# The order in which VectorE's scans and products with C write their waits, in a feed-forward, Mamba scan, feed-forward kernel

## The chip, the cores and the metric

The kernel runs on one core of a Trainium2 chip. The metric is the device time of one execution in microseconds, lower is better. Before the change three runs gave 792.10, 792.11 and 793.19 us, a median of 792.11 us. One more execution was taken by the hardware profiler; its span, from its first to its last instruction, is 788.1 us.

## The reference

```python
x = x + 0.5 * ffn(layernorm(x))      # 2048 tokens x 512 channels
x = x + ssm(layernorm(x))
x = x + 0.5 * ffn(layernorm(x))

def ffn(x):                          # w1, w2: 1408 x 512, w3: 512 x 1408, quantised to -1, 0, 1
    return (sigmoid(x @ w1.T) * (x @ w2.T)) @ w3.T

def ssm(x):                          # rank 128, 16 states a channel
    dt_raw, b, c = split(x @ W_x.T)
    dt = softplus(dt_raw @ W_dt.T + b_dt)
    # for each channel d and state n, along the tokens t:
    #   h[t] = exp(dt[t] * a[n]) * h[t-1] + dt[t] * b[n, t] * x[t]
    #   y[t] = sum over n of h[t] * c[n, t]
    return y + x * D
```

## The kernel before

Channels lie on the 128 partitions in four blocks (`KD`), tokens along the free dimension in eight chunks (`NC`) of 256 (`TC`). Each engine has a program of its own, and the engines meet only through semaphores. The middle part of the kernel goes chunk by chunk, and in a chunk state by state: 8 x 16 = 128 steps, numbered g. Work of both feed-forwards of neighbouring chunks is put between the steps by four written-out tables (`AT_PE`, `AT_ACT`, `AT_DVE`, `AT_POOL`), so every engine's order is fixed and the same in each chunk but the first and the last.

One step g = 16c + n on its engines:

- ScalarE computes `decay` = exp(dt * a) for two channel blocks at a time (`decays`, L727, into PSUM) and adds 1 to `decay_done` for each pair of blocks. It waits until VectorE has scanned what the buffer held before.
- GpSimd multiplies u = dt * x by the row b (`times_b`, L1104, "shared<-u,b_row") into one of four `dbx` buffers and adds 1 to `dbx_done`. Once a product with C is there it issues an accumulating DMA for it (`add_prod`, L1117) that sums into y or the residual.
- VectorE scans pair 0 (two scans, L911), then pair 1 (two scans, L911) into `states` in PSUM, adding 1 to `scan_done` with each scan. Then `times_c` (L922) multiplies all four blocks by the row c into one of seven `prod` buffers (`prod_done`), and `save_state` (L927) copies the last column of `states` to `last_state` (`state_saved`), except in the last chunk. Between these, VectorE does the feed-forwards' gates (`hidden`, L881), residuals (L888) and the layer norms' centring and scaling (L865, L869).
- TensorE (all matmuls under L402) does the up and down products ("work") and the layer norms' statistics ("stat").
- SyncE loads the rows b and c, four states at a time, into two buffers each (`b_loaded`, `c_loaded`).

The lines that the change touches are the waits of `scans` (L903 `dbx_done`, L904 `decay_done`, L906 `prod_done`, L908 `state_saved`) and of `times_c` (L918 `c_loaded`, L920 the accumulating DMA that last read the `prod` buffer, L921 `scan_done`). A Python call `dve.wait_ge` writes a wait; several of them stand ahead of one vector instruction. In the trace a wait can appear in two places: on the vector instruction, or as an instruction of VectorE's sequencer of its own (operation EVENT_SEMAPHORE, engine "DVEq"), which stands under the line of a wait.

Of the kernel before, what the change touches and what calls it, by code (L numbers as in the profile page):

```python
# [23 lines left out]
KD, KH = D // P, H // P  # L24
# [67 lines left out]
def macaron(nc, xT, w_xT, w_dtT, b_dt, a_log, d_param, w1T, w2T, w3T, outT):  # L92
    ctx = ExitStack()
    with ctx:
# [8 lines left out]
        def sem(name):  # L103
            return ctx.enter_context(nc.semaphore(name))
# [81 lines left out]
        first_dbx = sem("first_dbx")  # L186
# [25 lines left out]
        c_loaded = [sem("c_rows_even_loaded"), sem("c_rows_odd_loaded")]  # L212
# [5 lines left out]
        decay_done = sem("decay_done")  # L218
        dbx_done, scan_done = sem("dbx_done"), sem("scan_done")
# [27 lines left out]
        def added(c, n):  # L247

            return (odd_added if n % 2 else even_added)[c % 2], 16 * (NS // 2 * (c // 2) + n // 2 + 1)

        def prod_of(c, n):
            return prod[:, (NS * c + n) % PROD_RING, :, :]
# [18 lines left out]
        def first(c):  # L271
            return isinstance(c, int) and c == 0

        def last(c):
            return isinstance(c, int) and c == NC - 1
# [9 lines left out]
        def bcast(row):  # L285

            return row.unsqueeze(1).to_broadcast([P, KD, TC])
# [574 lines left out]
        def _(dve):  # L862
# [37 lines left out]

            def scans(c, n, pair):
                g = NS * c + n
                dve.wait_ge(first_dbx if g == 0 and pair == 0 else dbx_done, g + 1)  # L903
                dve.wait_ge(decay_done, 2 * g + pair + 1)  # L904
                if pair == 0 and last(c) and n > 0:
                    dve.wait_ge(prod_done, g)  # L906
                elif pair == 0 and g > 0:
                    dve.wait_ge(state_saved, g)  # L908
                for k in range(2 * pair, 2 * pair + 2):
                    state = 0.0 if first(c) else last_state[:, n, k:k + 1]  # L910
                    nc.vector.tensor_tensor_scan(out=states[:, k, :], data0=decay[pair][:, k % 2, :],  # L911
                                                 data1=dbx[:, g % DBX_RING, k, :], initial=state,
                                                 op0=ALU.mult, op1=ALU.add).then_inc(scan_done, 1)

            def times_c(c, n):
                g = NS * c + n
                group = g // ROWS
                dve.wait_ge(c_loaded[group % 2], 16 * (group // 2 + 1))  # L918
                if g >= PROD_RING:
                    dve.wait_ge(*added((g - PROD_RING) // NS, (g - PROD_RING) % NS))  # L920
                dve.wait_ge(scan_done, KD * (g + 1))  # L921
                nc.vector.tensor_tensor(prod_of(c, n), states[:, :, :], bcast(c_row[:, group % 2, n % ROWS, :]),  # L922
                                        ALU.mult).then_inc(prod_done, 1)

# [113 lines left out]
            def scan_chunk(c, par):  # L1038
                for s in range(NS):
                    beside_scan(c, par, 10 * s)  # L1040
                    scans(c, s, 0)
                    beside_scan(c, par, 10 * s + 1)
                    scans(c, s, 1)
                    beside_scan(c, par, 10 * s + 2)
                    times_c(c, s)
                    if not last(c):
                        save_state(c, s)
                    beside_scan(c, par, 10 * s + 3)
# [176 lines left out]
```

## Time and profile before

| what | value |
|---|---|
| median of three runs | 792.11 us |
| span of the profiled execution | 788.1 us |
| TensorE matmul busy | 644.3 us (82%) |
| VectorE busy | 662.6 us (84%) |
| ScalarE busy | 530.6 us (67%) |
| GpSimd busy | 604.7 us (77%) |
| VectorE busy in a middle chunk, 411 to 494 us | 78.27 of 83.00 us |

The profile tells the span of the profiled execution; the time outside it is known only as the difference to the runs' median, 792.11 - 788.1 = 4.0 us. The stages are: weights, their quantisation and the first feed-forward passes up to about 84.6 us; the eight chunks of scans from 84.6 to 739.6 us; the last feed-forward pass after that. Sequencer instructions (the waits) are not counted as busy. An operation of VectorE is shown by its start and its duration, and neighbours that wait for nothing overlap a little: the next one starts 0.08 to 0.09 us before the end of the one before it.

### The profile page before, as it was taken

The page shows a single profiled execution, that of the slowest core. Times are in us where ns is not written, and L with a number is a line of the kernel's source. Part 1 is how long each engine was busy: PE and PEld are TensorE (multiplying, and loading weights), DVE is VectorE, ACT ScalarE, POOL GpSimd, SP SyncE. Part 2 cuts the span into 40 slices and gives each one's busy share as a digit, 9 for nine tenths or more (in the row PEclk, how much of TensorE's full clock was granted, in tenths as well). Part 3 has the DMA queues.
Part 4 walks back from the last instruction along what each step waited for, and adds up shares of the span by engine and source line. Part 5 has one row for each costly group of instructions (what it writes and reads, how often), then busy time and mean ns, then how long its engine had stood idle before and what let it go on. Part 6 is the DMA issues. An engine that isn't in the chain of part 4 may idle for free.

```text
span 788.1 us, 13737 instructions
## 1 busy us (share of the span) xinstructions
PE 644.3 (82%) x4852; PEld 525.4 (67%) x4852; DVE 662.6 (84%) x1053; ACT 530.6 (67%) x1137; POOL 604.7 (77%) x479
## 2 busy tenths in 40 slices
PE   4697785579889988998899889988899887357878
PEld 3576663267668776886688767876787766245767
DVE  3872799689998999899989999899889987899721
ACT  5776665667686777766795779576867784556431
POOL 0081898589898998899889899799889978689512
PEclk9999998679999999999999999999999999578989
DMA  9500579668875897498668776788758875876000
GB/s 360 165 1 3 165 164 199 168 141 177 187 180 129 180 208 184 103 204 194 151 139 204 164 166 167 173 168 195 179 135 172 184 175 124 186 170 127 27 1 27
DMA packets 42437, 121.06 MB, mean 154 GB/s; under 512 B 5888, under 2 KB 14848, under 8 KB 42368
## 3 DMA queue, kind: packets, MB, share of 16 engines
q0 software_dynamic: 18864, 68.69, 45.9%
q1 hardware_dynamic: 23504, 51.49, 20.1%
q8 instruction: 38, 0.62, 0.3%
q14 instruction: 31, 0.25, 0.1%
HBM read 47.03 MB, written 4.46 MB: 65 GB/s over the span
## 4 chain that ended last, share of the span: by engine, by line
DVE 32%; PE 32%; issue 13%; ACT 13%; POOL 7%; DMA 2%; DVEq 1%; ACTq 0%; POOLq 0%
PE work L402 23%; DVE states L911 19%; PE stat L402 7%; DVE shared L922 7%; POOL hid_lo L1088 4%; ACT decay L727 3%; POOL shared L1104 2%; DMA shared<-shared 2%; DVE hid L881 2%; ACT L656 1%; PE decay L402 1%; ACT dt L715 1%; ACT q L745 1%; ACT L715 1%; ACT L659 1%
## 5 line engine op out<-in xcount | busy, mean ns | idle before, releaser
L402 PE MATMUL work<-x_hi,q 128*128 128x256 f16 x1408 | 328.0, 281 | 47.5 <-DVE hid L881 20.4
L1104 POOL TENSOR_TENSOR shared<-u,b_row 128x1024 f32<-128x1024 f32 x127 | 345.0, 2735 | 0.5
L402 PE MATMUL work<-x_lo,q 128*128 128x256 f16 x1408 | 326.9, 281 | 0.0
L911 DVE TENSOR_TENSOR_SCAN states<-decay,last_state,shared 128x256 f32<-128x256 f32 x448 | 303.7, 738 | 10.0 <-ACT decay L727 2.4
L727 ACT ACTIVATE decay<-dt,a_neg 128x256 f32<-128x256 f32 x512 | 220.2, 466 | 98.3 <-DVE states L911 97.5
L402 PEld LDWEIGHTS work<-x_hi,q 128*128 128x128 f16 x1408 | 142.3, 101 | 83.0 <-DVE hid L881 32.7
L1088 POOL TENSOR_TENSOR hid_lo<-hid,hid_hi 128x256 f16<-128x256 f32 x176 | 139.9, 1015 | 73.3 <-ACT hid_hi L690 73.1
L402 PE MATMUL work<-hid_hi,q 128*128 128x256 f16 x693 | 155.0, 274 | 14.8 <-POOL hid_lo L1088 7.8
L1117 POOL DMA_DIRECT2D shared<-shared x124 | 133.5, 1077 | 36.9 <-DVE shared L922 21.7
L922 DVE TENSOR_TENSOR shared<-states,c_row 128x1024 f32<-128x1024 f32 x128 | 155.5, 1215 | 5.8 <-issue 0.2
L402 PEld LDWEIGHTS work<-x_lo,q 128*128 128x128 f16 x1408 | 142.0, 101 | 21.8 <-issue 1.4
L402 PE MATMUL work<-hid_lo,q 128*128 128x256 f16 x693 | 155.0, 274 | 0.0
L682 ACT ACTIVATE tanh<-work 128x256 f32<-128x256 f32 x176 | 63.8, 373 | 73.7 <-PE work L402 63.3
L881 DVE SCALAR_TENSOR_TENSOR hid<-tanh,work 128x256 f32<-128x256 f32 x176 | 71.1, 409 | 28.2 <-ACT tanh L682 27.8
L402 PEld LDWEIGHTS work<-hid_hi,q 128*128 128x128 f16 x693 | 68.0, 98 | 30.4 <-issue 12.6
L402 PEld LDWEIGHTS work<-hid_lo,q 128*128 128x128 f16 x693 | 68.0, 98 | 9.6
L690 ACT ACTIVATE hid_hi<-hid 128x256 f16<-128x256 f32 x176 | 67.0, 409 | 4.1 <-DVE hid L881 4.0
L402 PE MATMUL stat<-square,mean_w 128*128 128x256 f32 x182 | 51.3, 425 | 16.7 <-ACT square L647 11.1
L1082 POOL TENSOR_TENSOR x_lo<-centred,x_hi 128x1024 f16<-128x1024 f32 x14 | 30.0, 2143 | 34.6 <-ACT x_hi L675 34.6
L402 PE MATMUL stat<-shared,mean_w 128*128 128x256 f32 x120 | 34.3, 435 | 25.7 <-DVE shared L888 14.5
L402 PEld LDWEIGHTS stat<-square,mean_w 128*128 128x128 f32 x182 | 35.9, 210 | 26.6 <-ACT square L647 13.9
L402 PEld LDWEIGHTS stat<-shared,mean_w 128*128 128x128 f32 x120 | 24.2, 213 | 31.6 <-DVE shared L888 16.7
(102 smaller groups left out, 569.5 us busy)
## 6 DMA issues: line engine op xcount, KB each, us to landing
shared<-shared POOLq DMA_DIRECT2D x131, 512.0 KB, 6.2
b_row<-bc_dram SPq DMA_DIRECT2D x32, 512.0 KB, 5.1
c_row<-bc_dram SPq DMA_DIRECT2D x32, 512.0 KB, 5.2
x_in<-xT SPq DMA_DIRECT2D x8, 512.0 KB, 6.2
outT<-shared SPq DMA_DIRECT2D x7, 512.0 KB, 3.2
shared<-w1T SPq DMA_DIRECT2D x4, 704.0 KB, 7.3
shared<-w2T SPq DMA_DIRECT2D x4, 704.0 KB, 11.8
shared<-w3T SPq DMA_DIRECT2D x3, 768.0 KB, 13.5
```

The lines of the kernel that those rows point to most:

```text
L402: return nc.tensor.matmul(out, lhsT, rhs, start=start, stop=stop)
L682: nc.scalar.activation(tanh[:, h % 3, :], bank_of(which, h)[:, 0, :], ACT.Tanh, scale=0.5 / X_SCALE).then_inc(tanh_done, 1)
L690: nc.scalar.activation(hid_hi[:, h, :], hid[:, hid_slot(which, h), :], ACT.Copy).then_inc(hi_done, 1)
L715: nc.scalar.activation(dt[:, par, m, :], bank[:, m % 2, :], ACT.Softplus, bias=bdt[:, m:m + 1]).then_inc(z_read, 1)
L727: ins = nc.scalar.activation(decay[pair][:, j, :], dt[:, par, k, :], ACT.Exp, scale=a_neg[:, k, n:n + 1])
L881: nc.vector.scalar_tensor_tensor(out=hid[:, hid_slot(which, h), :], in0=tanh[:, h % 3, :], scalar=1.0, in1=bank_of(which, h)[:, 1, :], op0 ...
L911: nc.vector.tensor_tensor_scan(out=states[:, k, :], data0=decay[pair][:, k % 2, :], data1=dbx[:, g % DBX_RING, k, :], initial=state, op0=A ...
L922: nc.vector.tensor_tensor(prod_of(c, n), states[:, :, :], bcast(c_row[:, group % 2, n % ROWS, :]), ALU.mult).then_inc(prod_done, 1)
L1082: nc.gpsimd.tensor_tensor(x_lo[:, which, :, :], centred[i][:, :, :], x_hi[:, which, :, :], ALU.subtract).then_inc(ln_lo[i], 1)
L1088: nc.gpsimd.tensor_tensor(hid_lo[:, h, :], hid[:, hid_slot(which, h), :], hid_hi[:, h, :], ALU.subtract).then_inc(lo_done, 1)
L1104: nc.gpsimd.tensor_tensor(dbx[:, g % DBX_RING, :, :], u[:, par, :, :], bcast(b_row[:, group % 2, n % ROWS, :]), ALU.mult).then_inc(dbx_don ...
L1117: nc.gpsimd.dma_start(total, prod_of(c, n), accum_op=ALU.add).then_inc(added(c, n)[0], 16)
```

## The change

In `scans` and in `times_c` the order of the waits is turned around: `scans` now writes the wait for the saved state (or, in the last chunk, for the last product) first, then that for the decay, then that for dbx; `times_c` writes the wait for the scans first and that for the row of C last. Which semaphores are waited for, and for which values, stays the same, as do all operations and their order.

```diff
             def scans(c, n, pair):
                 g = NS * c + n
-                dve.wait_ge(first_dbx if g == 0 and pair == 0 else dbx_done, g + 1)
-                dve.wait_ge(decay_done, 2 * g + pair + 1)
                 if pair == 0 and last(c) and n > 0:
                     dve.wait_ge(prod_done, g)
                 elif pair == 0 and g > 0:
                     dve.wait_ge(state_saved, g)
+                dve.wait_ge(decay_done, 2 * g + pair + 1)
+                dve.wait_ge(first_dbx if g == 0 and pair == 0 else dbx_done, g + 1)
                 for k in range(2 * pair, 2 * pair + 2):
...
             def times_c(c, n):
                 g = NS * c + n
                 group = g // ROWS
-                dve.wait_ge(c_loaded[group % 2], 16 * (group // 2 + 1))
+                dve.wait_ge(scan_done, KD * (g + 1))
                 if g >= PROD_RING:
                     dve.wait_ge(*added((g - PROD_RING) // NS, (g - PROD_RING) % NS))
-                dve.wait_ge(scan_done, KD * (g + 1))
+                dve.wait_ge(c_loaded[group % 2], 16 * (group // 2 + 1))
                 nc.vector.tensor_tensor(prod_of(c, n), states[:, :, :], bcast(c_row[:, group % 2, n % ROWS, :]),
```

## Rows read from the trace of the kernel before

**Rows 1.** The page: busy time of engines, and the chain's shares by engine and line.
```profile
PE 644.3 (82%) x4852; PEld 525.4 (67%) x4852; DVE 662.6 (84%) x1053; ACT 530.6 (67%) x1137; POOL 604.7 (77%) x479
...
DVE 32%; PE 32%; issue 13%; ACT 13%; POOL 7%; DMA 2%; DVEq 1%; ACTq 0%; POOLq 0%
PE work L402 23%; DVE states L911 19%; PE stat L402 7%; DVE shared L922 7%; POOL hid_lo L1088 4%; ACT decay L727 3%; POOL shared L1104 2%; DMA shared<-shared 2%; DVE hid L881 2%; ACT L656 1%; PE decay L402 1%; ACT dt L715 1%; ACT q L745 1%; ACT L715 1%; ACT L659 1%
```

**Rows 2.** Stage table: stretch in us, each engine's busy time (instructions), clock, DMA share.
```profile
84.60:161.70 77.10, 46.24 (x288) 34.07 (x286) 68.48 (x113) 50.96 (x112) 63.30 (x46) 0.84 0.70 161
...
411.00:494.00 83.00, 74.71 (x595) 61.84 (x593) 78.27 (x129) 61.85 (x138) 74.92 (x60) 1.00 0.76 172
...
660.00:738.50 78.50, 49.20 (x339) 38.68 (x337) 68.84 (x97) 38.78 (x90) 64.57 (x46) 0.76 0.66 141
```

**Rows 3.** Timeline of VectorE in a middle chunk: start, duration in us, operation.
```profile
466.81 1.22 DVE L922 TENSOR_TENSOR shared<-states,c_row 128x1024 f32<-128x1024 f32 x1
467.95 0.15 DVE L927 COPY last_state<-states 128x4 f32<-128x4 f32 x1
468.24 1.40 DVE L911 TENSOR_TENSOR_SCAN states<-decay,last_state,shared 128x256 f32<-128x256 f32 x2
```

**Rows 4.** Chain of work that ended last, same stretch: start, duration in us, what.
```profile
464.00 2.69 DVE states L911 x4
466.69 0.03 issue
466.72 0.05 DVEq L921
466.76 0.04 issue
466.81 1.22 DVE shared L922
468.03 0.08 DVE last_state L927
468.11 0.03 issue
468.14 0.05 DVEq L908
468.19 0.04 issue
...
471.27 0.02 issue
471.29 0.87 ACT decay L727 x2
```

**Rows 5.** VectorE's waits as sequencer instructions, by line: count, duration in ns min/median/max.
```profile
L904 DVEq EVENT_SEMAPHORE  x129: 21/21/21, 84.5 to 735.7; - x129
...
L906 DVEq EVENT_SEMAPHORE  x15: 49/50/50, 671.1 to 735.5; - x15
...
L908 DVEq EVENT_SEMAPHORE  x112: 49/50/1098, 88.9 to 666.4; - x112
...
L921 DVEq EVENT_SEMAPHORE  x128: 21/50/50, 87.2 to 738.3; - x128
```

**Rows 6.** Timeline of VectorE ahead of the scans: operations that wait for the one before.
```profile
26.98 0.75 DVE L952 TENSOR_SCALAR q<-shared,thr 128x1024 f16<-128x1024 f32 x1
27.76 1.28 DVE L954 SCALAR_TENSOR_TENSOR q<-shared,thr,q 128x1024 f16<-128x1024 f32 x1
```

**Rows 7.** Timeline of VectorE: the first and the last of 99 such gaps.
```profile
89.68 1.84 DVE L911 TENSOR_TENSOR_SCAN states<-decay,shared 128x256 f32<-128x256 f32 x3
91.62 1.23 DVE L922 TENSOR_TENSOR shared<-states,c_row 128x1024 f32<-128x1024 f32 x1
...
736.90 1.38 DVE L911 TENSOR_TENSOR_SCAN states<-decay,last_state,shared 128x256 f32<-128x256 f32 x2
738.41 1.23 DVE L922 TENSOR_TENSOR shared<-states,c_row 128x1024 f32<-128x1024 f32 x1
```

**Rows 8.** Chain of work: the last of the 39 such gaps that lie on it.
```profile
706.43 1.29 DVE states L911 x2
707.72 0.03 issue
707.75 0.05 DVEq L921
707.80 0.04 issue
707.84 0.09 DVE shared L922
```

**Rows 9.** Who VectorE waited for, whole span: total us, times, longest.
```profile
DVE hid L881 <- ACT tanh L682: 27.8, 28, 4.2
...
DVE states L911 <- ACT decay L727: 5.9, 7, 1.6
```

**Rows 10.** Groups on GpSimd, 415.2 to 498.3 us: busy us, mean ns, idle before.
```profile
L1104 POOL TENSOR_TENSOR shared<-u,b_row 128x1024 f32<-128x1024 f32 x17 | 45.0, 2649 | 0.1
```

**Rows 11.** Timeline of GpSimd: its products at three durations.
```profile
582.76 2.34 POOL L1104 TENSOR_TENSOR shared<-u,b_row 128x1024 f32<-128x1024 f32 x1
...
585.66 2.64 POOL L1104 TENSOR_TENSOR shared<-u,b_row 128x1024 f32<-128x1024 f32 x1
...
588.58 2.96 POOL L1104 TENSOR_TENSOR shared<-u,b_row 128x1024 f32<-128x1024 f32 x1
```

## The prediction, made before the changed kernel was run

> **What bounds the kernel now.** I read the page's busy shares and chain first, then the stage table, then VectorE's timeline beside the chain of the same stretch, and last VectorE's waits. The page shows no engine that is full: VectorE 84%, TensorE 82%, GpSimd 77%, and a chain that ended last of which VectorE and TensorE hold 32% each, ScalarE 13%, GpSimd 7%, and 13% "issue" [rows 1]. The stage table shows that this is a mean over unlike stages. In a middle chunk VectorE is busy 78.27 of 83.00 us, TensorE 74.71 and GpSimd 74.92 [rows 2]: VectorE is the fullest, but the chain runs back and forth between the engines. In the first and the last chunk it is busy 68.48 of 77.10 and 68.84 of 78.50 us [rows 2]. So a saving on VectorE counts only where the chain is on VectorE, and even there only until another path, nearly as long, takes over.
>
> **Where the waits stand today.** Within a step VectorE has two places where an operation needs the one just before it: the product with C (L922) needs the last scan, and the next step's first scan (L911) needs the saved state (L927), or in the last chunk the product. In VectorE's timeline the four scans end at 466.69 us by the chain and the product starts at 466.81, a gap of 0.12; the copy ends at 467.95 + 0.15 = 468.10 and the next scan starts at 468.24, a gap of 0.14 as these rounded rows have it [rows 3, 4]. The chain says what such a gap consists of: 0.03 us, then a sequencer instruction of 0.05 us at the line of the wait, L921 or L908, then another 0.04 us until the operation starts [rows 4]. The table of those sequencer instructions tells which waits are written as instructions of their own. They stand at L904 (129), L906 (15), L908 (112) and L921 (128) [rows 5], which is always the line of the wait written last. 112 + 15 + 1 is one for each of the 128 first pairs of scans, the other 128 at L904 are the second pairs, and 128 at L921 are the products. None stands at L903 or L918, the waits written first. So the wait written first rides on the vector instruction itself, and the others are folded into one sequencer instruction ahead of it. One of 21 ns goes with a single remaining wait, one of 50 ns with two: that reading fits L904, where one remains, and the first seven products, which have no DMA to wait for.
>
> **What a riding wait costs.** Ahead of the scans there are operations whose only wait, for the operation just before them, rides on them: L952 ends at 26.98 + 0.75 = 27.73 us, L954 starts at 27.76, a gap of 0.03 [rows 6]. On ScalarE, the decay L727, released by the scans, starts 0.02 us after the chain leaves them [rows 4]. So the price of such a dependence goes from 0.13 us to 0.03 us, 0.10 us less. The two ends for a scan that writes PSUM, for which no row shows a riding wait from its neighbour: 0.12 saved (all of the gap) and nothing. I take 0.10, since the chain splits the gap and 0.09 of it is sequencer instruction and dispatch, which go.
>
> **The change part by part.**
>
> - *Scans, first pair.* Riding now: dbx. Riding after: the saved state (or the product in the last chunk). Its sequencer instruction would hold decay and dbx, both usually long there, and can be done while the copy runs.
> - *Scans, second pair.* Riding after: the decay, instead of dbx. This helps only where the decay comes last, some of the 7 waits of 5.9 us in all for the decay [rows 9], at under 0.1 us each. I count nothing.
> - *Product with C.* Riding now: the row of C. Riding after: the scans. The sequencer instruction would hold the DMA of seven steps ago and the row of C.
> - *What gets worse.* Where dbx or the row of C comes last, it moves from the 0.03 us place to the 0.13 us place. No wait of VectorE's scans or products for GpSimd or a DMA is among those listed for them; the only one listed is for the decay [rows 9]. Cost nothing; without that cover it would be 0.10 us each time. The order of all operations stays, and what is queued behind a waiting one on VectorE is the same as before. No DMA and no queue is moved.
>
> How often is the dependence the wait that ends last? Where a gate, residual or norm stands between the two operations, it covers the gap, since the sequencer instruction is done behind its back (such neighbours overlap). Going through VectorE's timeline over all scans I count 99 gaps of about 0.13 us: 17, 11, 10, 10, 10, 10, 11 and 20 in chunks 0 to 7, the first before 91.62 and the last before 738.41 us [rows 7]. 99 x 0.10 = 9.9 us less work and gap for VectorE is the most that the change can give. Of these 99 the chain of work passes through 39 (6, 6, 4, 6, 4, 6, 3 and 4 a chunk); the last is the one at 707.84 us [rows 8]. The other 60 lie beside chain pieces on TensorE, ScalarE, GpSimd or a DMA. 39 x 0.10 = 3.9 us. Since all else keeps its order and its durations, the chain of before is 3.9 us shorter afterwards, and some other chain may be the longest then. That the chunks' counts alternate between 6 and 4 though the chunks are alike shows that two paths are nearly tied; I take the smaller count, 4 a chunk for eight chunks, 32 x 0.10 = 3.2 us. Span 788.1 - 3.2 = 784.9, and with the 4.0 us outside it 788.9 us.
>
> [...] What the rows show is a neighbour that waits for nothing starting 0.08 us before the end (466.81 + 1.22 against 467.95), a riding wait at 0.03 after it, a separate one at 0.13 after it [rows 3, 6]. [...]
>
> **The rivals.**
>
> 1. *Nothing measurable.* Either the end of a scan into PSUM sets the gap whatever the wait's place is (792.1, chance 0.04), or another path is within 1.5 us of the chain, so that the 3.9 us are swallowed by TensorE (74.71 of 83.00 us) or GpSimd [rows 2]. For it: the chain is on VectorE only 32% [rows 1]. Against it: those gaps' 0.09 us is named as sequencer and dispatch [rows 4]. Time of this second form: 790.6 to 792.1, chance 0.12.
> 2. *The edit doesn't do what it says.* Which wait rides might be chosen by something other than the written order. Against it: four lines and 384 instructions follow one rule [rows 5]. Time 792.1. Chance 0.02.
> 3. *More than the chain shows.* If ScalarE and GpSimd, which also wait for VectorE, start earlier and their paths are shortened alike, up to all 99 gaps count: 5 to 9.9 us, 782.2 to 787.1. Chance 0.10.
> 4. *Slower, by GpSimd.* Its products take 2.34, 2.64 or 2.96 us, in steps of 0.31 [rows 11], mean 2.649 in a middle chunk of 17 [rows 10]; closer packing on VectorE might push them up such steps. GpSimd has 83.00 - 74.92 = 8.1 us left in a chunk, so it becomes the bound when its products grow by 8.1 / 17 = 0.48 us on average. At two steps, 17 x 0.62 = 10.5 us, it is 2.4 us over, and six middle chunks give 792.1 + 14 = 806 us. One step costs no more than its share of the chain: 127 x 0.31 = 39 us of which 2% of 788 us of chain to 345 us of busy time, 0.046, is 1.8 us, and the time is still 790.7. Against it: VectorE is closed up by only 1.0 us of 83 in a chunk. Chance of over 0.2% slower 0.05, of ending within 0.2% 0.02.
>
> **How the numbers follow.** The forecast case (1.6 to 5 us gained, 787.1 to 790.5) has 0.65. About 0.2%, 1.6 us, is what a measurement of this kernel can tell from no change. Faster by more: 0.65 + 0.10 = 0.75. Same: 0.16 + 0.02 + 0.02 = 0.20. Slower: 0.05. The range reaches over the forecast case, down into the third rival (two thirds of it, to 784.5) and up through most of the first, to 792.0. What is left out is below 2 in 10. The predicted time is the likeliest case's, 788.9.
>
> **What would show it.** In the changed trace the scans' sequencer instructions should all stand at the line of the wait for dbx, those of the products at the line of the wait for the row of C; the gap from scan to product and from copy to scan should be 0.03 us, and VectorE's operations should keep their durations. It would be wrong if the gaps stay at 0.13 (rival 1 or 2), if the gaps go and the chunk time stays (the path step fails, rival 1), or if GpSimd's products lie over 2.65 us in a middle chunk (rival 4).

## The result, and the profile after

Five runs of the changed kernel gave 781.8 to 786.6 us, a median of 782.14 us, against 792.1 us of the kernel before (five runs, 789.7 to 793.2). The ratio over all these runs is 0.9898, 95% interval [0.9869, 0.9927]; that of the two medians alone would be 0.987. The change of about 1% is clear of noise and has the sign of the forecast, but the median lies 6.8 us below the predicted 788.9 and outside the range of 784.5 to 792.0. A second comparison beside 25 more runs of the kernel before (median 789.95) gave 784.1 and a ratio of 0.9915 [0.9888, 0.9941].

The spans fell from 788.1 to 782.6 us. First the waits as instructions of VectorE's sequencer (count, duration in ns min/median/max):

```profile
L908 DVEq EVENT_SEMAPHORE  x256: 21/21/2326, 83.3 to 729.5; - x128
...
L921 DVEq EVENT_SEMAPHORE  x128: 21/50/50, 87.1 to 729.6; - x128
```

L908 is now the wait for dbx and L921 the wait for the row of C: again only the line of the wait written last appears, and the riding ones have changed. Then VectorE's timeline at the place that [rows 3] shows, and the chain there:

```profile
463.75 0.73 DVE L911 TENSOR_TENSOR_SCAN states<-decay,last_state,shared 128x256 f32<-128x256 f32 x1
464.52 1.23 DVE L922 TENSOR_TENSOR shared<-states,c_row 128x1024 f32<-128x1024 f32 x1
465.66 0.15 DVE L927 COPY last_state<-states 128x4 f32<-128x4 f32 x1
465.85 1.40 DVE L911 TENSOR_TENSOR_SCAN states<-decay,last_state,shared 128x256 f32<-128x256 f32 x2
```

```profile
465.66 0.17 DVE last_state L927
465.83 0.02 issue
465.85 0.07 DVE states L911
```

463.75 + 0.73 = 464.48 to 464.52 and 465.66 + 0.15 = 465.81 to 465.85 are gaps of 0.04 us as rounded, where 0.12 and 0.14 stood. The trace's nanoseconds give about 35 ns at all 99 places, where 95 had 131 to 137 ns and four, products of chunk 0 that have no DMA to wait for, had 104 ns. The saving is 0.098 us at 95 places and 0.07 at four, and none of the old kind is left. The chain shows 0.02 us of "issue" and no sequencer instruction where it showed 0.03, 0.05 and 0.04 [rows 4]. The gap behind a scan into PSUM, 34 or 35 ns, is no longer than behind a copy, 34 to 36 ns.

Where the time went can be read by the first scan of each chunk in VectorE's timeline (the table below has all of them). Of the changed kernel:

```profile
329.01 0.75 DVE L911 TENSOR_TENSOR_SCAN states<-decay,last_state,shared 128x256 f32<-128x256 f32 x1
...
413.55 0.75 DVE L911 TENSOR_TENSOR_SCAN states<-decay,last_state,shared 128x256 f32<-128x256 f32 x1
...
495.92 0.75 DVE L911 TENSOR_TENSOR_SCAN states<-decay,last_state,shared 128x256 f32<-128x256 f32 x1
...
578.30 0.75 DVE L911 TENSOR_TENSOR_SCAN states<-decay,last_state,shared 128x256 f32<-128x256 f32 x1
```

Of the kernel before:

```profile
331.26 0.75 DVE L911 TENSOR_TENSOR_SCAN states<-decay,last_state,shared 128x256 f32<-128x256 f32 x1
...
415.19 0.75 DVE L911 TENSOR_TENSOR_SCAN states<-decay,last_state,shared 128x256 f32<-128x256 f32 x1
...
498.32 0.75 DVE L911 TENSOR_TENSOR_SCAN states<-decay,last_state,shared 128x256 f32<-128x256 f32 x1
```

| from first scan to first scan, us | chunk 0 | 1 | 2 | 3 | 4 | 5 | 6 |
|---|---|---|---|---|---|---|---|
| before | 77.11 | 86.43 | 83.13 | 83.93 | 83.13 | 84.60 | 84.10 |
| after | 76.01 | 86.24 | 82.37 | 84.54 | 82.37 | 82.38 | 83.62 |

What lies before the first scan went from 84.59 to 84.40 us, the last chunk with all behind it from 121.07 to 120.67. The middle chunks have the same order of work, and yet some are longer. The stage tables say why (stretch, its length, busy time of TensorE, its weight loads, VectorE, ScalarE, GpSimd, then TensorE's granted clock). Of the kernel before:

```profile
331.20:415.20 84.00, 76.45 (x596) 63.05 (x595) 78.57 (x130) 61.98 (x137) 75.03 (x61) 0.98 0.76 170
415.20:498.30 83.10, 74.81 (x596) 61.92 (x595) 78.37 (x129) 61.99 (x137) 74.88 (x61) 1.00 0.77 172
498.30:582.90 84.60, 76.48 (x595) 62.67 (x594) 78.40 (x129) 62.10 (x137) 74.74 (x61) 0.98 0.77 169
```

Of the changed kernel:

```profile
329.00:413.50 84.50, 77.41 (x594) 63.70 (x593) 78.74 (x129) 62.08 (x137) 74.76 (x61) 0.96 0.76 169
413.50:495.90 82.40, 74.87 (x596) 62.07 (x597) 78.47 (x129) 61.94 (x137) 74.92 (x61) 1.00 0.76 174
```

In the long chunks shown here TensorE was granted a lower clock for a part of the chunk (a mean of 0.50 from 369 to 372 us of the kernel before, and of 0.96 or 0.98 over such a chunk), and its busy time is up by 1.6 to 2.5 us; in the chunks at 1.00 both kernels repeat to 0.01 us. In these two profiles such a chunk costs 0.80 to 2.2 us more. How much of it falls where differs between executions of one kernel: chunk 0 of the changed kernel had a mean of 0.81 in this profile and 0.86 in its second, chunk 1 had 0.95 and 0.92, and chunk 3 had 0.96 in both. The total moves too: the means of its five runs go from 0.924 (786.6 us) to 0.943 (782.1 us). A middle chunk at a mean of 1.00, called undisturbed below, is therefore the sharper measure; only chunks 2 to 5 are compared, since chunks 0, 1 and 7 had no such profile and chunk 6 has a length of its own. It takes 83.13 us before and 82.37 after, 0.76 us less.

### The profile page after: what moved, and what is told of

The parts are those of the page before. It is cut to its first block, busy times and chain, and to the rows that moved or that the text cites. A ratio compares the mean times of both kernels' runs of the same rounds, so it can differ in the third digit from the quotient of the medians.

```text
span 782.6 us, 13737 instructions
## 1 busy us (share of the span) xinstructions
PE 643.4 (82%) x4852; PEld 524.5 (67%) x4852; DVE 664.4 (85%) x1053; ACT 530.9 (68%) x1137; POOL 603.6 (77%) x479
## 4 chain that ended last, share of the span: by engine, by line
PE 32%; DVE 28%; issue 15%; ACT 13%; POOL 9%; DMA 2%; DVEq 0%; ACTq 0%; POOLq 0%
PE work L402 23%; DVE states L911 16%; PE stat L402 7%; DVE shared L922 6%; POOL shared L1104 3%; ACT decay L727 3%; POOL hid_lo L1088 3%; POOL shared L1117 2%; DMA shared<-shared 2%; ACT L656 2%; DVE hid L881 1%; PE decay L402 1%; DVE centred L865 1%; ACT dt L715 1%; ACT q L745 1%
## 5 line engine op out<-in xcount | busy, mean ns | idle before, releaser
L1104 POOL TENSOR_TENSOR shared<-u,b_row 128x1024 f32<-128x1024 f32 x127 | 349.2, 2783 | 0.5
L911 DVE TENSOR_TENSOR_SCAN states<-decay,last_state,shared 128x256 f32<-128x256 f32 x448 | 304.0, 739 | 6.1 <-ACT decay L727 3.5
L1088 POOL TENSOR_TENSOR hid_lo<-hid,hid_hi 128x256 f16<-128x256 f32 x176 | 142.5, 1061 | 71.7 <-ACT hid_hi L690 71.6
L1117 POOL DMA_DIRECT2D shared<-shared x124 | 138.6, 1118 | 33.8 <-DVE shared L922 17.9
L402 PE MATMUL stat<-shared,mean_w 128*128 128x256 f32 x120 | 32.5, 418 | 23.4 <-DVE shared L888 12.1
```

The costliest lines, as they stand in the source:

```text
L402: return nc.tensor.matmul(out, lhsT, rhs, start=start, stop=stop)
L1088: nc.gpsimd.tensor_tensor(hid_lo[:, h, :], hid[:, hid_slot(which, h), :], hid_hi[:, h, :], ALU.subtract).then_inc(lo_done, 1)
L1104: nc.gpsimd.tensor_tensor(dbx[:, g % DBX_RING, :, :], u[:, par, :, :], bcast(b_row[:, group % 2, n % ROWS, :]), ALU.mult).then_inc(dbx_don ...
L1117: nc.gpsimd.dma_start(total, prod_of(c, n), accum_op=ALU.add).then_inc(added(c, n)[0], 16)
```

## The experiments

The theory after the result (A): VectorE works without a pause from a middle chunk's first scan to 56 us later, so each gap in that stretch counts in full, and those behind it count nothing. The rival (B): only the gaps on the inferred chain of work count, as the prediction had it. A third (C): the gain hangs on both edits together. Each ratio below is to runs of the kernel before taken in the same series; their medians were 790.4 us for the first four kernels, 789.95 for the next four, 789.85 for the one with ScalarE and the one with all engines, and 791.51 for the last two.

**One edit at a time.** In both kernels all else is as before.

```diff
             def times_c(c, n):
-                dve.wait_ge(c_loaded[group % 2], 16 * (group // 2 + 1))
+                dve.wait_ge(scan_done, KD * (g + 1))
...
-                dve.wait_ge(scan_done, KD * (g + 1))
+                dve.wait_ge(c_loaded[group % 2], 16 * (group // 2 + 1))
```

> The new order in the product with C alone (43 of the 99 gaps in the kernel before, those from the last scan to the product). Theory A, that VectorE sets the time nearly everywhere in the scan stage, so that nearly every gap counts: 43 x 0.098 us = 4.2 us at most, about 3.4 to 4.2 us faster than before. Theory B, that only the gaps on the chain of work count, as the prediction had it: 18 of the 43 lie on it, 1.8 us faster at most. Theory C, that the fixed orders of the engines make the gain depend on both edits together: the two halves do not add up to the whole gain of about 8 to 10 us.

Measured: 787.31 us, ratio 0.9948 [0.9927, 0.9969]; an undisturbed middle chunk takes 82.85 us:

```profile
247.40:330.30 82.90, 74.75 (x596) 62.04 (x595) 78.49 (x130) 61.99 (x137) 74.91 (x61) 1.00 0.77 172
```

The scans alone, with the scans' half of the diff:

> The new order in the scans alone (56 of the 99 gaps, those from the copy of the state, or the product in the last chunk, to the first scan; the second pair's waits change order too, with no gap there). Theory A: 56 x 0.098 us = 5.5 us at most, about 4.4 to 5.5 us faster. Theory B: 21 of the 56 lie on the chain, 2.1 us faster at most. Theory C: not the difference between the whole gain and what the products alone give.

Measured: 786.68 us, ratio 0.9937 [0.9915, 0.9959]; undisturbed chunks of 82.68 and 82.69 us. The two halves, 0.5% and 0.6%, add up to the whole of 0.9 to 1.0% within their intervals, and in the chunk 0.28 + 0.44 = 0.72 of 0.76 us. C falls. The gains of 2.5 to 5.8 and 3.2 to 6.7 us lie above what B allows at most (1.8 and 2.1 us); the next two aim at B directly.

**On the chain and off it.** The new order only where a list of steps says so:

```diff
+LATE_FIRST_SCANS = [7, 10, 22, 23, 25, 27, 39, 43, 55, 57, 59, 71, 75, 86, 87, 88, 91, 103, 107, 117, 118]
+LATE_FIRST_PRODUCTS = [2, 6, 7, 8, 24, 26, 32, 42, 48, 56, 58, 64, 74, 80, 90, 106, 117, 120]
...
+                if pair == 0 and g in LATE_FIRST_SCANS:
...
+                if g in LATE_FIRST_PRODUCTS:
```

> The new order only at the 39 gaps (21 before scans, 18 before products) through which the chain of work of the kernel before passes. Theories A and B both: 39 x 0.098 = 3.8 us at most; A expects nearly all of it, B 3 to 3.8. This run is the yardstick for the next.

Measured: 785.03 us, ratio 0.9913 [0.9892, 0.9934]; chunks 3 and 5, with six of these gaps each in their first 56 us, took 82.59 us, and chunk 2, with four, 82.79 us.

The other 60, with the complementary lists:

> The new order only at the 60 other gaps (35 before scans, 25 before products), which lie beside chain pieces on TensorE, ScalarE, GpSimd or a DMA. Theory B, the chain as the profile infers it is the path that sets the time: nothing, within 0.5 us of before. Theory A, VectorE sets the time there too and the inferred chain strays from it: 60 x 0.098 = 5.9 us at most, 4 to 6 us faster.

Measured: 787.69 us, ratio 0.9945 [0.9923, 0.9966], 2.7 to 6.1 us faster. Gaps off the chain count: B falls. In chunk 3 its list turns the scans 54, 56, 60 and 63, two of them in the first 56 us, and the chunk took 82.92 us; chunk 5, also with two there, took 82.94 us.

The gaps on the chain gave more than they hold: at least 0.66% where 39 x 0.098 = 3.8 us is 0.48%, and 0.87% and 0.55% add up to more than the whole. No gap explains that surplus; the intervals are wide enough to allow for the sum, and the times alone don't settle how large each share is. So I go on by the undisturbed chunk.

**Only where the chain strays, and only behind the stretch.**

```diff
+                if pair == 0 and 0 < c < NC - 1 and n in (6, 8, 9):
...
+                if 0 < c < NC - 1 and n == 8:
```

> The new order only in chunks 1 to 6, and there only at four gaps of a chunk that lie about 27.9, 38.2, 42.1 and 43.6 us after the chunk's first scan (scans of states 6, 8 and 9, product of state 8), three of which the inferred chain of the kernel before passes by on ScalarE, TensorE or GpSimd. Read by VectorE's own timeline, these gaps lie in a stretch of 56 us in which VectorE never stands idle, so each counts: a middle chunk that no low clock disturbs goes from 83.13 to 83.13 - 4 x 0.098 = 82.74 us, and the whole is 2.4 us faster at most. Read by the chain: 83.13 to 83.03 us and under 0.6 us faster.

Measured: 785.57 us, ratio 0.995 [0.9922, 0.9978]; three undisturbed chunks of 82.71 to 82.72 us, one here:

```profile
496.11 0.75 DVE L919 TENSOR_TENSOR_SCAN states<-decay,last_state,shared 128x256 f32<-128x256 f32 x1
...
578.83 0.75 DVE L919 TENSOR_TENSOR_SCAN states<-decay,last_state,shared 128x256 f32<-128x256 f32 x1
```

82.74 was expected by VectorE's timeline, 83.03 by the chain. The second, with `n in (12, 15)` for scans and no product:

> The new order only at two gaps of chunks 1 to 6 that lie 57.7 and 74.7 us after the chunk's first scan (scans of states 12 and 15), behind the point at 56.1 us at which ScalarE and TensorE take over and after which VectorE stands idle several times. Theory: no effect, an undisturbed middle chunk stays at 83.13 us and the time within 0.5 us. If instead VectorE's total of work and gaps set the time, the chunk would be 82.93 us and the time 1.2 us faster.

Measured: 790.48 us, ratio 0.9998 [0.9976, 1.0019]; the two undisturbed chunks (412.81 to 495.92 us and 245.82 to 328.93 us) take 83.11 us. Twelve gaps shortened and nothing gained, as expected: behind 56 us VectorE has idle time (waits of 3.2 us listed in chunk 4 of the kernel before) that takes up their 0.2 us a chunk.

**Another length of the gap.** The late wait is put in the middle and two waits are repeated behind it:

```diff
-                dve.wait_ge(first_dbx if g == 0 and pair == 0 else dbx_done, g + 1)
-                dve.wait_ge(decay_done, 2 * g + pair + 1)
+                dbx_ready = (first_dbx if g == 0 and pair == 0 else dbx_done, g + 1)
+                dve.wait_ge(*dbx_ready)
...
                     dve.wait_ge(state_saved, g)
+                dve.wait_ge(decay_done, 2 * g + pair + 1)
+                if pair == 0 and g > 0:
+                    dve.wait_ge(*dbx_ready)
+                    dve.wait_ge(decay_done, 2 * g + pair + 1)
```

and the product likewise, with the scans' wait second and the rest repeated behind it.

> The order of the kernel before, with the late wait in the first sequencer instruction and a second sequencer instruction of two repeated waits behind it, so that the gaps get longer by one such instruction, some 0.05 to 0.1 us each. If the eight gaps of VectorE's unbroken stretch set a middle chunk's time, an undisturbed chunk grows by 8 times what the gap grew (0.05 us: 83.5 us; 0.1 us: 83.9 us). If the time went by something else, such as when ScalarE or GpSimd are released, it would not follow the gap in proportion.

Measured: 786.81 us, ratio 0.9961 [0.9941, 0.9981], faster, not slower: the expectation of a longer gap missed. The gap got shorter, from 0.133 to 0.091 us. VectorE's timeline, and the sequencer instruction that now holds the wait for the saved state:

```profile
405.39 0.15 DVE L935 COPY last_state<-states 128x4 f32<-128x4 f32 x1
405.63 2.68 DVE L915 TENSOR_TENSOR_SCAN states<-decay,last_state,shared 128x256 f32<-128x256 f32 x4
```

```profile
L912 DVEq EVENT_SEMAPHORE  x127: 49/1031/2095, 88.9 to 731.7; - x127
```

Its median is 1031 ns where the one at L908 had 50 [rows 5]. Ahead of the scan shown it begins at 404.30 us and ends at 405.59, 0.046 us behind the end of the copy, so it has begun and stands open when the late semaphore comes; the one of before began only 0.04 us behind the copy's end (468.10 and 468.14, [rows 4]). I had the order of emission wrong too: the repeated pair (L911, at 404.20 us) went ahead of the late wait (L912, at 404.30 us), not behind. As a dose the run still serves: eight gaps x 0.042 us = 0.34 us off a chunk, 82.79 us; measured 82.87 and 82.88, and 83.07 in a third chunk at the full clock, which lost 0.2 us between its states 1 and 2 for a reason that stays open. The direction follows the gap, the size three quarters of it in two chunks and a fifth in the third; what the added sequencer instructions cost elsewhere is not known.

**The changed kernel again.**

> The changed kernel once more, beside the same runs of the kernel before. Eight of the ten gaps of an undisturbed middle chunk count: 82.37 us for a chunk as in its first profile, and 6 x 0.76 + 1.1 + 1.0 = 6.7 us faster as a whole where both kernels meet the same granted clock. Between executions the time moves by some 2 to 4 us with the granted clock, so single times from 7.8 (as in the runs of like clock) down to 4 us apart are expected.

Measured: 784.1 us, ratio 0.9915 [0.9888, 0.9941]; undisturbed chunks of 82.37, 82.38 and 82.37 us.

The undisturbed chunks among 2 to 5 of these kernels, with the count of shortened gaps in the first 56 us of the chunk (the kernel with gaps of 0.091 us is left out, since its saving is another):

| kernel | gaps counted | 83.13 less gaps x 0.098 | measured |
|---|---|---|---|
| before | 0 | 83.13 | 83.13 |
| late scans only | 0 | 83.13 | 83.11 |
| off the chain (chunks 3 and 5) | 2 | 82.93 | 82.92, 82.94 |
| products only | 3 | 82.84 | 82.85 |
| where the chain strays | 4 | 82.74 | 82.72 |
| on the chain (chunk 2) | 4 | 82.74 | 82.79 |
| scans only | 5 | 82.64 | 82.69 |
| on the chain (chunks 3 and 5) | 6 | 82.54 | 82.59, 82.59 |
| changed kernel | 8 | 82.35 | 82.37 |

All agree within 0.05 us. The same can be followed inside one chunk: in chunk 4 the changed kernel's scans of states 6, 8, 9 and 11 start 0.20, 0.35, 0.54 and 0.74 us earlier behind the chunk's first scan than those of the kernel before, with 2, 4, 6 and 8 shortened gaps passed.

**The same edit on other engines.** Four kernels start from the changed one. On ScalarE (in the reading of dt_raw, L696, likewise):

```diff
             def gate(f, which, h):
+                act.wait_ge(up_done, KH * f + h + 1)
                 if not (isinstance(f, int) and KH * f + h < 3):
                     act.wait_ge(hid_done, KH * f + h - (2 if h > 2 else 0))
-                act.wait_ge(up_done, KH * f + h + 1)
```

> The changed kernel, and on ScalarE too the wait that comes last is written first: in the gates the matmul's (up_done) ahead of hid_done, and in the reading of dt_raw the B and C projection's ahead of dt_raw's. In the kernel before, 37 gates wait for the matmul at 0.083 us behind its semaphore where a riding wait has 0.024, and 7 readings of dt_raw likewise. If every place counted: 44 x 0.06 = 2.6 us faster than the changed kernel. By VectorE's unbroken stretch of 56 us a middle chunk gains only where the path is on ScalarE and TensorE, in the last 27 us of it, some 3 to 5 such places: 0.2 to 0.3 us a chunk, 82.37 to about 82.1 us, and with the last pass of 11 gates 1.5 to 2.5 us in all. The rival: gates that wait for hid_done (11 in the kernel before) now pay the 0.06 instead, and nothing is left.

Measured: 782.87 us, ratio to the kernel before 0.9916 [0.9892, 0.994]; undisturbed chunks of 82.36 and 82.37 us. A miss: no gain in a middle chunk, and none that the times show. That these waits lie beside other work is the likely reason, which no run shows.

Everywhere (on TensorE the low parts' wait ahead of the high parts' and the projection of dt with its waits in reverse, on GpSimd the product's ahead of the accumulating DMA's):

> As the run before it, and in addition on TensorE (the low part of the hidden and normalised values ahead of the high part, the B and C reading ahead of dt_raw's in reversed order for the projection of dt) and on GpSimd (the product with C ahead of the accumulating DMA of two steps ago). If TensorE's and GpSimd's waits behave like VectorE's, another 0.5 to 2 us faster, mostly at the chunk's end and in the last chunk, where GpSimd waits for products with C. The rival: on GpSimd the accumulating DMA of two steps ago comes last in 11 waits of the kernel before, which then pay, and the time stays or rises by up to 1 us.

Measured: 780.81 us, ratio 0.9878 [0.986, 0.9897], the fastest of the kernels here by its median, though its interval overlaps that of the changed kernel. Its undisturbed chunks take 82.14 or 82.15 us:

```profile
330.30 0.75 DVE L911 TENSOR_TENSOR_SCAN states<-decay,last_state,shared 128x256 f32<-128x256 f32 x1
...
412.44 0.75 DVE L911 TENSOR_TENSOR_SCAN states<-decay,last_state,shared 128x256 f32<-128x256 f32 x1
```

To part the two:

> The changed kernel with TensorE's waits alone turned around (the low parts ahead of the high parts, the projection's waits in reverse). The run with all engines brought an undisturbed middle chunk from 82.37 to 82.15 us and the part behind the last scan from 50.4 to 48.6 us. Theory: both come from TensorE, which waits for GpSimd's low parts at 16 places and ends both stretches, so this run shows 82.15 and 48.6 us too. The rival: GpSimd's waits brought the 0.22 us, and this run shows 82.37 us.

Measured: 782.25 us, ratio 0.9889 [0.9856, 0.9922]; undisturbed chunks of 82.23 us, 50.4 us behind the last scan.

> The changed kernel with GpSimd's wait alone turned around (the product with C ahead of the accumulating DMA of two steps ago). Theory: GpSimd is not on the path in a middle chunk, so 82.37 us stays, and 50.4 us behind the last scan; at most the last chunk, in which sums wait for the last products, gets shorter than 70.3 us. The rival: 82.15 us.

Measured: 782.38 us, ratio 0.9869 [0.9824, 0.9914]; undisturbed chunks of 82.22 and 82.23 us, but one of 82.36 as well, and 48.8 us behind the last scan. Both expectations missed. Either engine's edit gives 0.14 us of a chunk by itself and both give 0.22, so GpSimd is not off the path as I had it. All of it comes behind VectorE's unbroken stretch: up to state 12's first scan, 56.87 us into the chunk, the three kernels run like the changed one to 0.01 us; TensorE's edit has gained 0.07 us at state 13's, and GpSimd's nothing yet at state 15's. The shorter end came with GpSimd's edit, not TensorE's. In that execution the last chunk was longer by 0.9 us (71.1 against 70.2) and had a mean clock of 0.78 instead of 0.73. But the kernel with all engines also has the short end, with a last chunk like the changed kernel's in length (70.4 us) and in granted clock (0.73), and no profile without GpSimd's edit has less than 49.7 us there. So the edit is the likelier cause; one profile of each kernel is all there is for it.

## Why the prediction missed

- *Which wait rides, and what it costs.* Right. At the lines of these waits stand 384 sequencer instructions before and after [rows 5], each at the line of the wait written last. The term of 0.10 us measured 0.098, at 95 of 99 places and 0.07 at four. The place of the wait has its price in the traces: the next operation starts 0.08 to 0.09 us before the end of the one before it when no wait holds it, 0.035 us behind it with a riding wait, 0.133 behind it with a sequencer instruction.
- *What gets worse.* Nothing that the traces show. VectorE's idle time ahead of scans is 6.6 us in all against 6.7: the list has 4.7 us for the decay against 5.9 [rows 9], but 1.9 us against 0.8 under "issue", since one wait of 1.1 us in chunk 0 changed its name. No scan and no product is listed as waiting for GpSimd or a DMA.
- *How many gaps count.* Wrong, and this is the first step that failed: "Of these 99 the chain of work passes through 39 ... The other 60 lie beside chain pieces on TensorE, ScalarE, GpSimd or a DMA", and then the cut to 32. In a middle chunk 4 were counted and 8 count. The chain is inferred, and it strayed. Here is a part of it, of the kernel before:

```profile
438.02 1.32 DVE states L911 x2
439.34 0.04 issue
439.39 0.97 POOL hid_lo L1088
440.35 0.14 issue
440.49 2.79 PE work L402 x24
443.28 0.03 issue
443.31 0.02 DVEq L886
443.33 0.39 issue
443.73 2.02 DVE states L911 x3
445.74 0.09 DVE shared L888
```

  and VectorE's timeline of the same microseconds:

```profile
437.94 2.67 DVE L911 TENSOR_TENSOR_SCAN states<-decay,last_state,shared 128x256 f32<-128x256 f32 x4
440.52 1.20 DVE L865 TENSOR_TENSOR centred<-shared,stat 128x1024 f32<-128x1024 f32 x1
441.65 1.21 DVE L922 TENSOR_TENSOR shared<-states,c_row 128x1024 f32<-128x1024 f32 x1
442.77 0.15 DVE L927 COPY last_state<-states 128x4 f32<-128x4 f32 x1
443.06 2.04 DVE L911 TENSOR_TENSOR_SCAN states<-decay,last_state,shared 128x256 f32<-128x256 f32 x3
```

  VectorE's operations follow each other with the usual overlap of 0.08 to 0.09 us, but for the one gap of 0.13 us between the copy and the scans behind it, so none of them waited for GpSimd or TensorE, whatever the chain says. From 415.3 to 471.2 us the list of VectorE's waits, which leaves out gaps under 0.15 us, is empty; in the rest of that chunk it is not:

```profile
DVE shared L888 <- PE work L402: 1.4, 1, 1.4
DVE hid L881 <- ACT tanh L682: 0.9, 2, 0.7
DVE centred L869 <- ACT stat L659: 0.7, 1, 0.7
DVE states L911 <- issue: 0.2, 1, 0.2
```

  That is the reading that would have given 8 gaps. How the chain strays can be seen here: "443.31 0.02 DVEq L886" is the wait written for a residual (L888). In the trace it stands between the scans that start at 443.06 and 443.73, and the residual starts only at 445.65, 2.34 us behind it. The chain goes from the scan at 443.73 back to that record and from there to TensorE, though the scan starts 0.09 us before the one ahead of it ends. Whether it strays in this way at all 60 places is not shown.
- *The alternation of 6 and 4.* It was taken for two nearly tied paths and served to cut 39 to 32. The undisturbed chunks speak against that: of the eight gaps in the first 56 us of chunks 2, 4 and 5 the chain held 4, 4 and 6, and in the changed kernel all three take 82.37 to 82.38 us. The inference falls differently in alike chunks.
- *The bound over it.* The 99 gaps, 9.9 us, were the right upper end for the changed kernel, whose two ratios give 8 and 6.7 us, and stood as a rival at 0.10. By chunks the two profiles differ by 0.76 in each of two undisturbed pairs (chunks 2 and 4) and by 0.19, 1.10, 0.20, 0.48 and 0.40 us ahead of the scans, in chunk 0, chunk 1, chunk 6 and the last with all behind it; the whole span by 5.5 us. Taking the extra of chunk 3 and 5 (0.80 and 1.47) out of before and that of chunk 3 (2.17) out of after leaves 5.4 us. The forecast had 3.2.
- *The time outside the span.* The second step that failed: "with the 4.0 us outside it". Of the changed kernel's runs the spans are known too, and a run is 1.8 us longer than its span (784.39 - 782.6). The profiled execution of before, 788.1 us, was thus one of about 789.9, 2.2 us under the median it was set against. Those 2.2 us were the scatter between executions and no overhead. With what the spans differ by and 1.8 the sum is 788.1 - 5.5 + 1.8 = 784.4, the profiled execution of after.
- *From 784.4 to the median of 782.1.* That profiled execution had a chunk at 84.54 where 82.37 is the undisturbed length; without it 782.2. Whether the executions of the median had no such chunk is not known, since only one was profiled. The gains by the two ratios, 8 and 6.7 us, are more than the 5.4 of the profiles; their intervals reach down to 5.8 and 4.7 us. Whether closer work on VectorE also makes low clock rarer can't be told from these runs. So of the 6.8 us between forecast and median 2.3 are the count of gaps (5.5 for 3.2), 2.2 the time outside the span, and the last 2.3 lie between one execution and the median of five. By all that the runs show, that last part is scatter, so some of the distance is chance; without it the time, 784.4, would have ended 0.1 us under the range.
- *A stretch misread.* The 68.84 of 78.50 us for the last chunk are of 660 to 738.5 us, and that chunk begins at 667.0; from there VectorE is busy 66.30 of 71.30 us. No term of the sum hangs on it.
- *The rivals.* GpSimd's products took 2.79 us on average in chunk 4 (the second row below) against 2.65 before [rows 10], which the prediction had named as a sign of the slower case. It is no sign: in the kernel before the average was 2.90 in chunk 5 (the first row), and in the changed kernel's second profile 2.63 in chunk 4 (the third). It scatters between chunks and executions, and GpSimd is busy only 74.92 of 82.40 us there. The rival of more gain than the chain shows was nearest, but its reason was that the paths of ScalarE and GpSimd are shortened too. What the undisturbed chunks show is that VectorE's own unbroken stretch was shortened. For the first form of the first rival, given 0.04, no run shows a reason: the gap behind a scan, 132 to 134 ns before (104 or 105 at four places), is now 34 or 35 ns.

```profile
L1104 POOL TENSOR_TENSOR shared<-u,b_row 128x1024 f32<-128x1024 f32 x17 | 47.7, 2896 | 0.1
...
L1104 POOL TENSOR_TENSOR shared<-u,b_row 128x1024 f32<-128x1024 f32 x17 | 46.6, 2788 | 0.1
...
L1104 POOL TENSOR_TENSOR shared<-u,b_row 128x1024 f32<-128x1024 f32 x17 | 44.7, 2631 | 0.1
```

## What to carry to other kernels

Write the wait that ends last first among an instruction's waits: on VectorE it then rides on the instruction and costs 0.035 us behind a neighbour, where the last-written one costs 0.133. Turned around in the same way, ScalarE's gates gained nothing in a middle chunk (82.36 and 82.37 us against 82.37). Count what such a saving is worth by the engine's own timeline, stretch by stretch: where its list of waits was empty, every gap counted here, whatever the inferred chain said. Measure it by a repeated stage that no low clock disturbs (here to 0.05 us, but for one chunk of 83.07 us and one of 82.36) before trusting a median, and set a profiled span against its own execution's time.

## What was not expected of the hardware

A wait has three prices on VectorE, by where it stands: riding 0.035 us, in a sequencer instruction that already stands open 0.091, in one that begins only behind the operation waited for 0.133 (0.104 where that instruction holds a single wait and lasts 21 ns instead of 50). And TensorE's granted clock is low for part of a chunk (0.50 from 369 to 372 us of the kernel before), not alike in two executions of one kernel (0.95 and 0.92 in chunk 1 of the changed one); in the last chunk (a mean of 0.73 to 0.78) and behind the last scan (0.92 to 0.93) it was low for a part in every profile. One such chunk among 2 to 5 costs 0.5 to 2.3 us over all profiles, as much as 5 to 23 of these savings.
